# Fused attention over 40 fields: relu of most steps on VectorE, and attend between the two head pairs of the scores

## The edit

The relu of steps 0 to 29 is made by VectorE, at the head of its loop iteration, with `tensor_scalar` and a maximum with zero; the last two stay on ScalarE. In iterations 3 to 30 attend of step n-3 is issued between the two head pairs of the scores of step n-1 instead of behind both. The whole diff:

```diff
--- before.py
+++ after.py
@@ -302,6 +302,7 @@
                     act.wait_ge(y_stored[n % YB], 16 * SIDES * (n // YB))
                 if n < LAST:
                     act.wait_ge(sum_ready, n + 1)
+                    act.wait_ge(y_ready, n)
                     nc.scalar.activation(y_rows[:, n % YB], y_sum[:, n % 3], ACT.Relu).then_inc(y_ready, 1)
                 else:
                     for j in range(2):
@@ -338,7 +339,7 @@
                     swap_maxima(n - LAG_SCORES)
                 if exists(n - LAG_SHIFT) and n - LAG_SHIFT != LAST - 1:
                     exponentials(n - LAG_SHIFT)
-                if exists(n - LAG_STORE):
+                if exists(n - LAG_STORE) and n - LAG_STORE >= LAST - 1:
                     relu(n - LAG_STORE)
 
         @block.vector
@@ -432,7 +433,16 @@
                         nc.vector.tensor_tensor(y_sum[:, n % 3, half(j)], res[:, n % RB, half(j)], y_att[:, n % 2, half(j)],
                                                 ALU.add).then_inc(last_sum_ready, 1)
 
+            def relu(n):
+                if n >= YB:
+
+                    dve.wait_ge(y_stored[n % YB], 16 * SIDES * (n // YB))
+                dve.wait_ge(sum_ready, n + 1)
+                nc.vector.tensor_scalar(y_rows[:, n % YB], y_sum[:, n % 3], 0.0, None, ALU.max).then_inc(y_ready, 1)
+
             for n in range(GROUPS):
+                if exists(n - LAG_STORE) and n - LAG_STORE < LAST - 1:
+                    relu(n - LAG_STORE)
                 if exists(n - LAG_SHIFT) and n - LAG_SHIFT < LAST - 1:
                     max_of_keys(n - LAG_SHIFT)
                 if exists(n + 2) and n > 0:
@@ -478,7 +488,7 @@
                             pe.wait_ge(bias_low_made, 1)
                     project(o_bank[:, bank, 0:TOK], w_second[:, columns], tokens(x_low[:, n % XB]), 1).then_inc(made, 1)
 
-            def scores(n):
+            def scores(n, between=None):
                 if n < 2:
 
                     pe.wait_ge(scores_cleared, n + 1)
@@ -489,6 +499,8 @@
                 pe.wait_ge(k_ready, n + 1)
                 for pair in range(HEADS // 2):
                     if pair == 1:
+                        if between is not None:
+                            attend(between)
 
                         pe.wait_ge(first_heads_made, n + 1)
                     for stack in range(STACKS):
@@ -558,8 +570,10 @@
             for n in range(GROUPS):
                 if exists(n):
                     queries_and_keys(n)
+                if n == LAG_ATTEND:
+                    pe.wait_ge(sums_set, MEMBERS * VB)
                 if exists(n - LAG_SCORES) and n - LAG_SCORES < LAST:
-                    scores(n - LAG_SCORES)
+                    scores(n - LAG_SCORES, n - LAG_ATTEND if LAG_ATTEND <= n < LAST else None)
                 if n == LAST:
 
                     shift(n - LAG_SHIFT)
@@ -570,9 +584,7 @@
                     continue
                 if n == LAG_SHIFT:
                     pe.wait_ge(picks_ready, 2 + MEMBERS)
-                if n == LAG_ATTEND:
-                    pe.wait_ge(sums_set, MEMBERS * VB)
-                if exists(n - LAG_ATTEND):
+                if exists(n - LAG_ATTEND) and n > LAST:
                     attend(n - LAG_ATTEND)
                 if n == LAG_SHIFT:
```

## The computation

```python
B, F, E = x.shape            # 2048, 40, 64
H, D = 4, 32
q = (einsum('bfe,oe->bfo', x, Wq) + bq).reshape(B, F, H, D)
k = (einsum('bfe,oe->bfo', x, Wk) + bk).reshape(B, F, H, D)
v = (einsum('bfe,oe->bfo', x, Wv) + bv).reshape(B, F, H, D)
att = softmax(einsum('bfhd,bghd->bhfg', q, k) / sqrt(E), axis=-1)
out = einsum('bhfg,bghd->bfhd', att, v).reshape(B, F, H * D)
y = relu(out + einsum('bfe,oe->bfo', x, Wr) + br)
```

## Where the time went without the edit

| | |
|---|---|
| time, three runs | 156.25, 159.17, 159.25 us; median 159.17 |
| profiled execution | 158.51 us; span of its slowest core 156.7 us |
| busy share of the span | PE 89%, ACT 84%, POOL 75%, DVE 72% |
| mean of one, POOL | m_diag 1373 ns, x_low 859 ns, y_sum 1279 ns |
| mean of one, ACT relu | y_rows<-y_sum 128x512, 633 ns |
| granted TensorE clock | full from about 30 us on |

### Its profile

One profiled execution on the slowest core, in us unless ns is written; L12 is line 12 of the kernel. 1 busy time (PEld: TensorE's weight loads), 2 busy tenths in 40 slices (PEclk: granted clock), 3 DMA queues, 4 the chain that ended last, 5 costly groups with the idle time before them and its releaser, 6 DMA issues.

```text
span 156.7 us, 8536 instructions; the slowest of 8 cores (153.7 to 156.7 us)
## 1 busy us (share of the span) xinstructions
PE 139.4 (89%) x3531; PEld 115.9 (74%) x3531; DVE 112.5 (72%) x368; ACT 132.1 (84%) x363; POOL 117.1 (75%) x119
## 2 busy tenths in 40 slices
PE   7489739999999999999999999999999999997850
PEld 2187629888888888888888888888788888885740
DVE  4776616777777777777877777777777778776762
ACT  3438842899999999999999999999989999998681
POOL 7774642688888888888887888888877888856760
PEclk9968996999999999999999999999999999999999
DMA  1899940001110111110111111111111111111123
GB/s 63 221 286 332 350 198 9 6 6 42 48 46 25 66 45 48 41 48 30 36 34 42 46 46 46 48 46 44 46 46 46 40 39 35 33 42 46 48 90 121
DMA packets 4471, 11.48 MB, mean 73 GB/s; under 512 B 912, under 2 KB 1168, under 8 KB 4176
## 3 DMA queue, kind: packets, MB, share of 16 engines
q1 hardware_dynamic: 4432, 10.93, 21.2%
HBM read 5.69 MB, written 5.24 MB: 70 GB/s over the span
## 4 chain that ended last, share of the span: by engine, by line
PE 79%; issue 6%; DVE 4%; POOL 3%; DMA 2%; ACT 2%; POOLq 1%; SPq 0%; DVEq 0%
PE vr_bank L456 21%; PE o_bank L544 20%; PE s_buf L500 19%; PE o_bank L456 11%; PE s_buf L523 8%; DMA w_raw<-w_in 2%; POOL m_diag L214 2%; POOL y_sum L223 1%; DVE y_att L424 1%; POOLq L58 1%; ACT v_bd L273 1%; DVE w_high L368 1%; DVE s_buf L398 1%; DVE y_sum L432 1%; DVE w_first L372 0%
## 5 line engine op out<-in xcount | busy, mean ns | idle before, releaser
L214 POOL TENSOR_TENSOR m_diag<-m_split,ident 128x640 bf16<-128x640 bf16 x32 | 43.9, 1373 | 28.6 <-DVE m_split L413 28.6
L273 ACT COPY v_bd<-vr_bank 64x256 f32<-64x256 f32 x128 | 47.7, 372 | 3.6 <-PE vr_bank L456 1.2
L398 DVE TRANSPOSE_TENSOR_REDUCE s_buf<-s_buf 128x20 f32<-128x640 f32 x32 | 27.7, 865 | 20.6 <-PE s_buf L500 20.6
L223 POOL TENSOR_TENSOR y_sum<-res,y_att 128x512 f32<-128x512 f32 x31 | 39.6, 1279 | 2.6 <-DVE y_att L424 0.5
L500 PE MATMUL s_buf<-qT,kT 32*40 32x40 f32 x2048 | 33.4, 206 | 6.3 <-issue 2.5
L544 PE MATMUL o_bank<-v_bd,pT 128*40 128x66 f32 x1024 | 37.5, 226 | 1.6 <-ACT pT L297 0.8
L500 PEld LDWEIGHTS s_buf<-qT,kT 32*40 32x40 f32 x2048 | 25.7, 116 | 16.6 <-issue 8.5
L456 PE MATMUL vr_bank<-w_first,x_high 128*128 128x256 f32 x128 | 35.3, 307 | 0.9 <-ACT res L278 0.9
L544 PEld LDWEIGHTS o_bank<-v_bd,pT 128*40 128x40 f32 x1024 | 32.1, 119 | 4.0 <-issue 1.5
L456 PE MATMUL vr_bank<-w_second,x_low 128*128 128x256 f32 x128 | 32.6, 287 | 0.0
L424 DVE TENSOR_TENSOR y_att<-o_bank,r_sum 128x256 f32<-128x256 f32 x64 | 27.2, 425 | 4.3
(11 more groups left out here) (43 smaller groups left out, 120.0 us busy)
## 6 DMA issues: line engine op xcount, KB each, us to landing
y<-y_rows SPq DMA_DIRECT2D x64, 80.0 KB
x_raw<-xT_in SPq DMA_DIRECT2D x1, 2560.0 KB, 20.3
x_raw<-xT_in SPq DMA_DIRECT2D x1, 1280.0 KB, 12.3
x_raw<-xT_in SPq DMA_DIRECT2D x1, 640.0 KB, 7.8
x_raw<-xT_in SPq DMA_DIRECT2D x2, 160.0 KB, 4.5
x_raw<-xT_in SPq DMA_DIRECT2D x1, 320.0 KB, 6.7
w_raw<-w_in SPq DMA_DIRECT2D x1, 256.0 KB, 3.9
bias_raw<-bias_in SPq DMA_DIRECT2D x1, 160.0 KB, 3.0
```

The lines of the kernel that those rows point to most:

```text
L214: pool.tensor_tensor(m_diag[:], m_split[:, n % 2].unsqueeze(2).to_broadcast([P, BLOCKS, QUAD]), ident[:].unsqueeze(1).to_broadcast([P, BLO ...
L223: pool.tensor_tensor(y_sum[:, n % 3], res[:, n % RB], y_att[:, n % 2], ALU.add).then_inc(sum_ready, 1)
L273: nc.scalar.copy(v_bd[HALF * m:HALF * (m + 1), n % VB, side::SIDES, :, m, 0:DIM], vr_bank[HALF * side:HALF * (side + 1), m::MEMBERS, 0:OUT ...
L398: nc.vector.tensor_reduce(m_part[n % 2].rearrange("k (t b) -> k t b", t=2), s_buf[n % 2][:, :, 0:TOK].rearrange("k t (b c) -> k t b c", c= ...
```

## Expected

TensorE bounds the old kernel at 4.17 us a step; a new loop through VectorE's key copy takes 1.68 + 2.99 + 0.42 = 5.09 us, 0.92 more, for about 27 steps, adding some 25 us: 183 us, range 173 to 193.

## Measured

Slower: a run takes 18.2% more time than it did.

The changed kernel takes 185.75 us, the median of 4 runs (184.17 to 186.84), against 158.54 us before (four runs, one more than in the table of the kernel before); the ratio is 1.182, with a 95% interval of 1.163 to 1.201. The profiled execution's slowest core has a span of 184.5 us, before 156.7 us. In what follows times are medians over all runs of a kernel, while the ratios leave out slow runs (over 1.5% above the fastest of the kernel, or with the cores of one die slower at a lower granted clock), so that the ratio of the relu alone rests on two of its four runs, 170.18 and 172.68 us.

The account below looks back on a forecast made before the run.

Parts of the forecast that it names:

- two bounds: Relu's price on VectorE, from plain operations out of SBUF: 0.33 us for 320 elements a partition, 0.46 for 512 over half the partitions.
- 27 steps: Number of the 32 steps for which the loop through the key copy was said to hold, adding some 25 us.
- The second loop: Relu on VectorE waits for GpSimd's residual sum behind that step's diagonals; slightly under 5 us, said to change nothing.
- the wait between the head pairs: On TensorE, the second head pair's wait for the first; the reordering could remove 0.21 us a step.
- the rival of the forecast: Key copy's wait mostly hidden, only the 0.21 us a step gained: near 153 us; faster by over 2% had chance 0.03.
- the further loss: TensorE idling nearly a fifth of each step might lower its granted clock and lose more; no size given.

Follow-up runs that it names:

- the relu alone: The kernel before with only the relu moved to VectorE at the head of the iteration, attend left behind both head pairs: 173.06 us, ratio 1.082.

## Review

### Why the prediction was right

The forecast was 183 us, in a range of 173 to 193, from a step that grows from 4.17 to 5.09 us. Measured were 185.75 us and 5.16 us.

The main cause of the loss: attend stands in front of the second head pair, its second half waits for VectorE's key copy of the same step, and the maximum that VectorE takes ahead of its next key copy waits for that second pair. So each step runs once through both engines in series. The forecast said this, and the trace shows it: in the changed kernel the chain goes key copy, half of attend, second pair, maximum, normalise, relu, rounding, key copy, in 5.16 us, while TensorE, 98% busy before between 30 and 80 us, is 88% busy there (the stretch, its us, then the busy us of PE, PEld, DVE, ACT and POOL, the granted clock, DMA share and GB/s; before, then changed):

```profile
30.00:80.00 50.00, 48.95 (x1321) 41.69 (x1320) 39.00 (x133) 47.37 (x132) 41.15 (x36) 1.00 0.12 40
30.00:80.00 50.00, 44.09 (x1067) 35.24 (x1065) 34.80 (x118) 33.82 (x97) 32.72 (x29) 1.00 0.11 33
```

With the second half of attend alone put back behind the scores the kernel took 172.78 us, and with only the key copy moved ahead of the rounding 179.20 us, with all work unchanged. The second of these is the stricter proof: it takes no work off TensorE or VectorE, and shortens this one loop, until that of the relu (below) stops it.

The terms:

- From the start of the key copy to that of the maximum: forecast 1.68 us, measured 1.81. The half of attend was counted as half of an unbroken attend, 0.53 us. Released by a signal it takes 0.67, and the signal 0.14 in place of 0.08; the second pair, without its own wait, took 0.49 in place of 0.51, and the maximum started 0.02 us behind it and not 0.07.
- From the maximum to the next key copy with the relu: forecast 2.99 + 0.42 = 3.41 us, measured 3.35. The relu's 0.42 us was a choice between two bounds, 0.33 and 0.46 us, and its record has just that length. But consecutive records on VectorE overlap, and the relu moves the next operation by 0.33 (94.65 to 94.98). The 0.03 us between the rounding and the key copy were left out.
- The two errors, 0.13 us too little and 0.06 too much, half cancel, which is luck: 5.09 against 5.16. With 27 steps that is 2 us; the forecast was 2.75 us low.
- The second loop, where the relu waits for GpSimd's residual sum, was put at slightly under 5 us and called without effect. With the relu moved to VectorE and attend left behind the scores the kernel took 173.06 us and a step 4.79 us. It is real, costs 8% or about 13 us by itself, and is hidden behind the longer loop in the changed kernel. "Without effect" held for the forecast time, not for a repair: with the key copy moved ahead of the rounding the trace shows this loop setting the step, at 4.93 us.
- Two losses in parallel loops don't add. The new place of attend alone lengthened a step by 0.65 us, the relu on VectorE alone by 0.62, both by 0.99 and not 1.27. The relu's share in the full change is its 0.33 us in the key copy's loop: 27 steps make 9 us, and with the relu back on ScalarE the kernel took 9.6 us less, 176.13.
- One step was missed: the wait between the head pairs, 0.21 us, was taken as what the reordering could give. With only the first half of attend between the pairs the kernel took 160.91 us, 2.2 us more than before, at 4.21 us a step. The scores gave 0.16 us back, and attend and the projection of values took 0.16 more (0.12 and 0.04). So the gain of 0.21 us a step, by which the rival of the forecast came to 153 us, did not appear even with the loops open. That is shown for half of attend; the whole can't stand there with the loops open.
- A third loop was not seen: normalise, VectorE's scaling of attend's output, frees the bank, then come projection, first pair, attend, second pair and maximum. With attend in its new place and the relu on ScalarE, 176.13 us, it is as long as that through the key copy, 4.82 us. It is shorter than the changed kernel's step because the relu isn't in it. So taking the relu off VectorE again brings the order no further than 176 us.
- TensorE's granted clock stayed at its full level between 30 and 150 us, although TensorE idled in every step, so the further loss that the forecast named for a falling clock did not come there. Idle was forecast nearly a fifth of a step, and its matmuls leave 12%. At the end the slowest core was granted 0.62 between 168 and 172 us, where another core kept 1.00; no run isolates what that cost.

### What to carry to other kernels

Before moving work in an in-order queue, write down the loop: start at one instruction, follow queue order and waits to the same instruction of the next step, and add the durations. Any loop that closes once a step and is longer than the busiest engine's step sets the time, however idle the engines are. Do it for both engines that the move touches, list every loop, and take the longest; the next ones say what a repair can give back.

A wait that is already satisfied costs nothing where it stands; moved earlier it can close a loop. Moving only the half whose operand is ready early cost 1.6% (0.9 to 2.3), where moving both halves cost 11%. That pair of runs also takes half of attend out of the bank's loop, so it does not isolate the wait; the key copy moved earlier in the changed kernel, with all work left in place, does, and gave 6.5 us back.

### What the runs showed of the hardware

A VectorE operation out of SBUF can be held back by GpSimd for as long as GpSimd's instruction runs. The relu on 128x512 took 0.42 us with GpSimd idle and 1.20 us when it started 0.38 us into a GpSimd sum of 1.29 us; it always ended 0.28 to 0.29 us after the sum. The rounding of 128x320 took 0.33 us where it started just ahead of the diagonals and 0.97 us when it fell into them. GpSimd pays less when it is second: the sum took 1.38 to 1.40 us where a relu had started 0.16 us before it and 1.27 to 1.30 elsewhere in that kernel, the diagonals 1.39 with the rounding just ahead and 1.26 without. VectorE's copies and maxima out of PSUM kept their 0.49 and 0.86 us beside the same GpSimd work. So the relu at the head of the iteration, where it waits for the sum to end, at least never collides with it.

The Trainium skill has the rule for this, in "SBUF — State Buffer", section "Who interferes with whom": VectorE and GpSimd share a pair of ports under an exclusive lock, `tensor_scalar` and casts within SBUF can take it in their two-port modes when their operands allow these, and whichever instruction comes second is blocked until the first has finished. The trace agrees for VectorE, with the relu ending 0.28 to 0.29 us after GpSimd's sum however early it started; GpSimd behind VectorE lost 0.12 to 0.14 us.

Filling the wait between two groups of small matmuls on TensorE with other matmuls was worth nothing in this kernel: 0.16 us less in the scores, 0.16 us more around them.
